# Loading the next tile's x in four column parts instead of one transfer

## The chip, the core and the metric

The kernel runs on one core of one Trainium2 chip. Its measure is the device time of one execution, in microseconds. Three runs of the kernel before gave 1346.71, 1346.90 and 1346.98 us (median 1346.9). The profile that is read here is of one further execution, which took 1346.46 us; the span from its first to its last instruction is 1344.6 us.

## The reference

The input is a batch of 4096 rows, each with 32 fields of 64 float32 numbers, and a weight matrix of 64 x 64 for each of the 496 pairs of fields (i, j) with i < j. For each pair, the vector of field i is multiplied by the pair's matrix, and the result is multiplied element by element by the vector of field j:

```
v_i = feature_emb[:, idx_i, :]
v_j = feature_emb[:, idx_j, :]
proj = jnp.einsum('bpe,pfe->bpf', v_i, W)
return proj * v_j
```

The output has 4096 x 496 x 64 float32 numbers, 520 MB; the input x has 33.6 MB, the weights 8.4 MB.

## The kernel before, in words

The batch is cut into 32 tiles of 128 rows. All weights are loaded once by SP at the start (line 174) and stay on the chip. For each tile the x rows (128 partitions x 2048 numbers, 8192 bytes a partition, 1 MB) are loaded into one of two buffers of `x_rows`. TensorE turns x, two fields at a time, into `x_turned` (the "turn", line 217: eight transposes for each half of the fields), ScalarE copies a turned half out of the matmul memory (line 195), and TensorE multiplies the turned fields by the weights (lines 252 and 260, the even and the odd field of a couple). VectorE multiplies each product by the x rows of field j and writes the result into `stage` (line 298). SP stores `stage` to the output (line 170).

The work of a tile is written out by hand as 21 steps of two sides each. A side is a **unit**, so a tile has 42 units; VectorE adds 1 to the semaphore `unit_done` after each. Four slots of the matmul memory are used in a ring of 44 places a tile: 42 units and two turns. The second half of a tile's own x is turned before step 6. The first half of the *next* tile's x is turned before step 18, which is before unit 36; TensorE waits there (line 271) until the next x has landed.

Seven stores leave a tile, each a group of fields, when units 7, 15, 19, 27, 35, 39 and 41 are done. A row of a partition has 30208, 26112, 9728, 22016, 17920, 13824 and 7168 bytes in them, in this order; they are called store 0 to store 6. Store 2 and store 6 share one place in `stage`, so VectorE, before it begins store 2's units (unit 16), waits until store 6 of the tile before has landed (line 296).

Two queues carry the transfers: SP's (the weights and the stores) and ScalarE's (x). ScalarE's instructions of a tile are, in order: wait until the tile before is done (line 202), ask for the next tile's x (line 203), copy the second half of this tile's x when it is turned (line 204), copy the first half of the next tile's x when it is turned (line 206). The names that the change touches are `load_x` (line 189), `tile` of ScalarE (line 198) and `x_landings` (line 161), the count that TensorE (lines 271 and 277) and VectorE (line 284) wait for.

Of the kernel before, what the change touches and what calls it, by code (L numbers as in the profile page):

```python
# [10 lines left out]
P = 128  # L11
BATCH, FIELDS, EMBED = 4096, 32, 64
# [42 lines left out]
UNITS = 2 * N  # L55
# [5 lines left out]
TURN_SECOND_BEFORE = 6  # L61
# [2 lines left out]
LAST_STEP_OF_FIRST = max(s for s in range(N) for side in STEPS[s] for p in side if p[0] // 2 < GROUPS // 2)  # L64
assert TURN_SECOND_BEFORE < FIRST_STEP_OF_SECOND and LAST_STEP_OF_FIRST < TURN_NEXT_BEFORE
SLOTS = 4
RING_A_TILE = UNITS + 2
assert RING_A_TILE % SLOTS == 0

# [36 lines left out]
def build(nc, x, wt, out):  # L106
    with ExitStack() as ctx:  # L107
        def sbuf(name, shape):
            return ctx.enter_context(nc.sbuf_tensor(name, shape, F32))

        def sem(name):
            return ctx.enter_context(nc.semaphore(name))

        w = sbuf("w", [P, W_COLS])
        x_rows = sbuf("x_rows", [P, 2, FIELDS * EMBED])
# [5 lines left out]
        x_landed = [sem(f"x_landed{b}") for b in range(2)]  # L121
# [7 lines left out]
        unit_done = sem("unit_done")  # L129
# [4 lines left out]
        def over_tiles(engine, tile):  # L134
            tile(0, 0, True, False)
            with engine.Fori(0, (TILES - 2) // 2) as n:  # L136
                tile(2 * n + 1, 1, False, False)
                tile(2 * n + 2, 0, False, False)
            tile(TILES - 1, 1, False, True)
# [5 lines left out]
        def slot_at(place):  # L145
            return slots[place % SLOTS]

        SECOND_PLACE = 2 * TURN_SECOND_BEFORE
        NEXT_PLACE = 2 * TURN_NEXT_BEFORE + 1
        FIRST_TURN_SLOT = slots[SLOTS - 1]  # L150

# [7 lines left out]
            return t * (16 * STORES_AT[place]) + 16 * STORE_PLACE[:k].count(place)  # L159

        def x_landings(t, buffer):
            return (t - buffer) * 8 + 16

        @block.sync
        def _(sp):
            def tile(t, buffer, first, last):
                for k in range(STORES):
                    sp.wait_ge(unit_done, t * UNITS + LAST_UNIT_OF_STORE[k] + 1)
                    a, n = STORE_START[k], STORE_COLS[k]
                    sp.dma_start(out[bass.ds(t * P, P), a:a + n], stage_of(k)).then_inc(stored[STORE_PLACE[k]], 16)  # L170

            for g in sorted(range(GROUPS), key=lambda g: FIRST_STEP_OF_GROUP[g]):
                a, n = GROUP_START[g], GROUP_PAIRS[g] * EMBED
                sp.dma_start(w[:, a:a + n], wt[:, a:a + n]).then_inc(w_landed[g], 16)
            over_tiles(sp, tile)

            for place in range(PLACES):
                sp.wait_ge(stored[place], 16 * STORES_AT[place] * TILES)
# [7 lines left out]

        @block.scalar
        def _(act):
            def load_x(t, buffer):
                act.dma_start(x_rows[:, buffer, :], x[bass.ds(t * P, P), :]).then_inc(x_landed[buffer], 16)  # L190

            def evacuate_turned(count, half, slot):
                act.wait_ge(half_turned, count)
                a = half * GROUPS // 2
                nc.scalar.activation(x_turned[:, a:a + GROUPS // 2, :],  # L195
                                     slot[:, :].rearrange("p (g b) -> p g b", b=P), COPY).then_inc(x_turned_ready, 1)

            def tile(t, buffer, first, last):
                if not last:
                    if not first:  # L200

                        act.wait_ge(unit_done, t * UNITS)
                    load_x(t + 1, 1 - buffer)
                evacuate_turned(2 * t + 2, 1, slot_at(SECOND_PLACE))
                if not last:
                    evacuate_turned(2 * t + 3, 0, slot_at(NEXT_PLACE))

            load_x(0, 0)
            evacuate_turned(1, 0, FIRST_TURN_SLOT)
            over_tiles(act, tile)  # L210

        @block.tensor
        def _(pe):
# [7 lines left out]
            def wait_for_slot(t, place, first, last):  # L221

                before = place - SLOTS
                if before == NEXT_PLACE and last:
                    before -= SLOTS
                if before == SECOND_PLACE:
# [38 lines left out]
            def tile(t, buffer, first, last):  # L265
                for p in range(N):
                    if p == TURN_SECOND_BEFORE:
                        wait_for_slot(t, SECOND_PLACE, first, last)
                        turn(buffer, 1, slot_at(SECOND_PLACE))
                    if p == TURN_NEXT_BEFORE and not last:  # L270
                        pe.wait_ge(x_landed[1 - buffer], x_landings(t + 1, 1 - buffer))
                        wait_for_slot(t, NEXT_PLACE, first, last)
                        turn(1 - buffer, 0, slot_at(NEXT_PLACE))
                    multiply(t, buffer, p, first, last)

            pe.wait_ge(identity_ready, 1)
            pe.wait_ge(x_landed[0], x_landings(0, 0))
            turn(0, 0, FIRST_TURN_SLOT)
            over_tiles(pe, tile)

        @block.vector
        def _(dve):
            def tile(t, buffer, first, last):
                dve.wait_ge(x_landed[buffer], x_landings(t, buffer))
                opened = set()
                for p in range(N):
                    for half in range(2):
                        multiplied = (even_multiplied, odd_multiplied)[half]
                        dve.wait_ge(multiplied, t * N + p + 1)  # L289
                        slot, col = slot_at(place_of(2 * p + half)), 0  # L290
                        for i, j, pairs in STEPS[p][half]:
                            k, n = STORE_OF_FIELD[i], pairs * EMBED
                            if k not in opened:
                                opened.add(k)
                                if not first or STORE_PLACE[k] in STORE_PLACE[:k]:
                                    dve.wait_ge(stored[STORE_PLACE[k]], stores_before(t, k))
                            a = (first_pair(i) + j - i - 1) * EMBED - STORE_START[k]
                            done = nc.vector.tensor_tensor(stage_of(k)[:, a:a + n], slot[:, col:col + n],  # L298
                                                           x_rows[:, buffer, j * EMBED:j * EMBED + n], MULT)
                            col += n  # L300
                        done.then_inc(unit_done, 1)

            over_tiles(dve, tile)
# [22 lines left out]
```

## Time and profile before

| What | Value |
|---|---|
| median of three runs | 1346.9 us |
| the profiled execution | 1346.46 us |
| its span | 1344.6 us |
| TensorE matmul busy | 1277.1 us (95% of the span) |
| VectorE busy | 1179.4 us (88%) |
| ScalarE busy | 66.8 us (5%) |
| mean rate of the transfers | 418 GB/s |
| granted TensorE clock, mean | 0.978 |

The busy share of TensorE is not work at its peak, since matmuls are pipelined and their ends are modelled. The transfers are drawn as 9 tenths or more busy in all but the last of the 40 slices of the span. The page's chain of work that ended last is 42% TensorE, 39% transfers and 12% VectorE. What a single stage waits for is seen only inside a tile.

### The profile page before, as it was taken

The numbers are of one execution on the slowest core, as the hardware profiler recorded it, in microseconds if no ns is written. First come the engines' busy times: TensorE is split into PE (matmuls) and PEld (weight loads), VectorE is DVE, ScalarE is ACT, GpSimd is POOL, SyncE is SP. The second block draws the span as 40 slices with busy tenths as digits, with TensorE's granted clock in tenths as the row PEclk, the third lists the DMA queues.
The fourth block names the chain that finished last, engine by engine and source line by source line (L and its number), as shares of the span: only waits on it lengthen the run. The fifth ranks groups of instructions, "written<-read, shape, count | busy, mean of one in ns | idle before, by whom it ended". The sixth has DMA issues, their size and how long they took to land.

```text
span 1344.6 us, 16055 instructions
## 1 busy us (share of the span) xinstructions
PE 1277.1 (95%) x5504; PEld 659.0 (49%) x5504; DVE 1179.4 (88%) x1504; ACT 66.8 (5%) x65; POOL 0.7 (0%) x6
## 2 busy tenths in 40 slices
PE   7999999999999999999999999999999999999994
PEld 3555454454445454554554554544455445554452
DVE  5999898998989989899898998998988989989895
ACT  0000000000000000000000000000000000000000
POOL 0000000000000000000000000000000000000000
PEclk9999999999999999999999999999999999999997
DMA  9999999999999999999999999999999999999998
GB/s 397 419 428 431 426 432 429 416 433 425 421 420 419 418 431 424 427 403 411 427 420 416 415 416 431 418 419 424 421 409 429 414 422 415 404 432 425 412 396 348
DMA packets 39177, 562.18 MB, mean 418 GB/s; under 512 B 4480, under 2 KB 4864, under 8 KB 10496
## 3 DMA queue, kind: packets, MB, share of 16 engines
q1 hardware_dynamic: 34560, 528.50, 93.7%
q10 hardware_dynamic: 4608, 33.56, 5.9%
q8 instruction: 6, 0.10, 0.0%
q14 instruction: 3, 0.02, 0.0%
HBM read 41.94 MB, written 520.09 MB: 418 GB/s over the span
## 4 chain that ended last, share of the span: by engine, by line
PE 42%; DMA 39%; DVE 12%; issue 5%; DVEq 0%; SPq 0%; ACT 0%
DMA out<-stage 38%; PE slot L252 23%; PE slot L260 17%; DVE stage L298 12%; PE slot L217 3%; DMA x_rows<-x 1%; SPq L170 0%; DVEq L289 0%; ACT x_turned L195 0%; DVEq L136 0%; DVEq L107 0%
## 5 line engine op out<-in xcount | busy, mean ns | idle before, releaser
L298 DVE TENSOR_TENSOR stage<-slot,x_rows 128x512 f32<-128x512 f32 (+15 forms) x1504 | 1179.4, 852 | 149.9 <-PE slot L252 98.8
L252 PE MATMUL slot<-w,x_turned 64*128 64x512 f32 (+5 forms) x2624 | 1086.6, 540 | 40.5 <-DVE stage L298 39.0
L260 PE MATMUL slot<-w,x_turned 64*128 64x512 f32 (+3 forms) x2368 | 976.2, 542 | 0.8
L260 PEld LDWEIGHTS slot<-w,x_turned 64*128 64x128 f32 x2368 | 398.8, 190 | 418.7 <-DVE stage L298 261.4
L252 PEld LDWEIGHTS slot<-w,x_turned 64*128 64x128 f32 x2624 | 418.8, 188 | 217.1 <-DVE stage L298 180.7
L195 ACT ACTIVATE x_turned<-slot 128x1024 f32<-128x1024 f32 x64 | 65.5, 1023 | 1235.0 <-PE slot L217 1235.0
L217 PE MATMUL slot<-identity,x_rows 128*128 128x128 f32 x512 | 70.8, 282 | 8.4 <-DMA x_rows<-x 8.4
L217 PEld LDWEIGHTS slot<-identity,x_rows 128*128 128x128 f32 x512 | 55.5, 142 | 31.7 <-DVE stage L298 18.9
L195 ACT ACT_TABLE_LOAD x1 | 1.3, 1283 | 1.2 <-PEq L319 1.2
L184 POOL TENSOR_SCALAR_AFFINE_SELECT identity<-identity 128x128 f32<-128x128 f32 x1 | 0.3, 293 | 0.2 <-POOL identity L182 0.2
L182 POOL MEMSET identity<- 128x128 f32 x1 | 0.2, 205 | 0.3 <-POOLq L319 0.3
L319 POOL MEMSET const-bfloat16-1.0<- 128x1 bf16 x1 | 0.1, 101 | 0.0
L319 POOL MEMSET const-uint8-127<- 128x1 uint8 x1 | 0.1, 101 | 0.0
L319 POOL MEMSET const-float32-0.0<- 128x1 f32 x1 | 0.1, 98 | 0.2 <-issue 0.2
L319 POOL MEMSET const-float32-1.0<- 128x1 f32 x1 | 0.1, 98 | 0.0
## 6 DMA issues: line engine op xcount, KB each, us to landing
out<-stage SPq DMA_DIRECT2D x32, 3776.0 KB, 18.5
out<-stage SPq DMA_DIRECT2D x32, 3264.0 KB, 18.6
out<-stage SPq DMA_DIRECT2D x32, 2752.0 KB, 16.8
out<-stage SPq DMA_DIRECT2D x32, 2240.0 KB, 19.0
out<-stage SPq DMA_DIRECT2D x32, 1728.0 KB, 18.0
out<-stage SPq DMA_DIRECT2D x32, 1216.0 KB, 17.1
x_rows<-x ACTq DMA_DIRECT2D x32, 1024.0 KB, 11.9
out<-stage SPq DMA_DIRECT2D x32, 896.0 KB, 17.8
```

Source lines behind the costliest of these rows:

```text
L182: nc.gpsimd.memset(identity[:, :], 0.0).then_inc(identity_zeroed, 1)
L184: nc.gpsimd.affine_select(out=identity[:, :], in_=identity[:, :], compare_op=NOT_EQUAL, fill=1.0, base=0, pattern=[[-1, P]], channel_multi ...
L195: nc.scalar.activation(x_turned[:, a:a + GROUPS // 2, :], slot[:, :].rearrange("p (g b) -> p g b", b=P), COPY).then_inc(x_turned_ready, 1)
L217: last = nc.tensor.transpose(slot[:, n * P:(n + 1) * P], x_rows[:, buffer, g * P:(g + 1) * P], identity[:, :])
L252: done = nc.tensor.matmul(even_slot[:, col:col + cols], x_turned[0:EMBED, i // 2, :], w[0:EMBED, wcol:wcol + cols], start=True, stop=True)
L260: done = nc.tensor.matmul(odd_slot[:, col:col + cols], x_turned[EMBED:P, i // 2, :], w[EMBED:P, wcol:wcol + cols], start=True, stop=True)
L298: done = nc.vector.tensor_tensor(stage_of(k)[:, a:a + n], slot[:, col:col + n], x_rows[:, buffer, j * EMBED:j * EMBED + n], MULT)
L319: nc = bacc.Bacc("TRN2", target_bir_lowering=False, num_devices=1)
```

## The change

The load of a tile's x is cut into four transfers of eight fields each (512 numbers, 2048 bytes a partition). The table `X_PART_AT = [0, 7, 14, 21]` says after how many units of the current tile the parts of the next tile's x are asked for. Each part adds 16 to the same semaphore, so that the count TensorE and VectorE wait for is four times as high: all four parts must have landed. The copy of the second turned half stands in ScalarE's order before the first part whose number is above `TURN_SECOND_BEFORE` (6), which is part 1.

```
+X_PARTS = 4
+X_PART_COLS = FIELDS // X_PARTS * EMBED
+X_PART_AT = [0, 7, 14, 21]
...
         def x_landings(t, buffer):
-            return (t - buffer) * 8 + 16
+            return ((t - buffer) * 8 + 16) * X_PARTS
...
-            def load_x(t, buffer):
-                act.dma_start(x_rows[:, buffer, :], x[bass.ds(t * P, P), :]).then_inc(x_landed[buffer], 16)
+            def load_x(t, buffer, part):
+                fields = slice(part * X_PART_COLS, (part + 1) * X_PART_COLS)
+                act.dma_start(x_rows[:, buffer, fields], x[bass.ds(t * P, P), fields]).then_inc(x_landed[buffer], 16)
...
             def tile(t, buffer, first, last):
-                if not last:
-                    if not first:
-                        act.wait_ge(unit_done, t * UNITS)
-                    load_x(t + 1, 1 - buffer)
-                evacuate_turned(2 * t + 2, 1, slot_at(SECOND_PLACE))
+                for part in range(X_PARTS):
+                    if X_PART_AT[part] > TURN_SECOND_BEFORE and X_PART_AT[part - 1] <= TURN_SECOND_BEFORE:
+                        evacuate_turned(2 * t + 2, 1, slot_at(SECOND_PLACE))
+                    if not last:
+                        if X_PART_AT[part] or not first:
+                            act.wait_ge(unit_done, t * UNITS + X_PART_AT[part])
+                        load_x(t + 1, 1 - buffer, part)
...
-            load_x(0, 0)
+            for part in range(X_PARTS):
+                load_x(0, 0, part)
```

ScalarE's rows for one tile inside the loop, before. `ISA` on line 190 is the wait for the tile before, the DMA is the load of x, and the two ACTIVATE are the copies of the two turned halves:

```order
L190 ISA [waits unit_done]
L190 DMA x_rows<-x 128x2048
L193 ISA
L195 ACTIVATE x_turned<-slot 128x1024 [waits half_turned]
L193 REGISTER_ALU
L195 ACTIVATE x_turned<-slot 128x1024 [waits half_turned]
```

The same tile after (the lines have moved by 5 to 7). Each DMA is one part:

```order
L196 ISA [waits unit_done]
L196 DMA x_rows<-x 128x512
L199 ISA
L201 ACTIVATE x_turned<-slot 128x1024 [waits half_turned]
L211 REGISTER_ALU
L196 ISA [waits unit_done]
L196 DMA x_rows<-x 128x512
L211 REGISTER_ALU
L196 ISA [waits unit_done]
L196 DMA x_rows<-x 128x512
L211 REGISTER_ALU
L196 ISA [waits unit_done]
```

Part 0 stands where the whole load stood. Parts 1, 2 and 3 stand behind the copy of the second half, each behind a wait of its own, and ahead of the copy of the next tile's first half.

ScalarE's rows at the start of the program, before, with the first tile's load and the second tile's:

```order
L190 DMA x_rows<-x 128x2048
L195 ACT_TABLE_LOAD
L195 ACTIVATE x_turned<-slot 128x1024 [waits half_turned]
L190 DMA x_rows<-x 128x2048
L195 ACTIVATE x_turned<-slot 128x1024 [waits half_turned] x2
```

And after:

```order
L196 DMA x_rows<-x 128x512 x4
L201 ACT_TABLE_LOAD
L201 ACTIVATE x_turned<-slot 128x1024 [waits half_turned]
L196 DMA x_rows<-x 128x512
L201 ACTIVATE x_turned<-slot 128x1024 [waits half_turned]
L196 DMA x_rows<-x 128x512 [waits unit_done] x3
L201 ACTIVATE x_turned<-slot 128x1024 [waits half_turned]
```

The first tile's x is asked for at once, in four transfers one after the other; the second tile's is spread over the first tile.

## Rows read from the trace of the kernel before

**Rows 1.** The page's DMA queues: packets, MB, share of 16 engines' time

```profile
q1 hardware_dynamic: 34560, 528.50, 93.7%
q10 hardware_dynamic: 4608, 33.56, 5.9%
```

**Rows 2.** Windows, three stretches: us, busy of five engines, PEclk, DMA share, GB/s

```profile
54.65:93.86 39.21, 39.19 (x174) 20.15 (x176) 36.82 (x48) 2.05 (x2) 0.00 (x0) 1.00 1.01 430
...
629.72:672.65 42.93, 40.82 (x175) 21.33 (x176) 36.83 (x48) 2.05 (x2) 0.00 (x0) 0.96 1.00 415
54.65:1248.81 1194.16, 1156.04 (x4990) 596.44 (x4992) 1068.81 (x1364) 59.36 (x58) 0.00 (x0) 0.98 1.00 421
```

**Rows 3.** Waits in total: engine line, waited for: us, times, longest

```profile
DVE stage L298 <- DMA out<-stage: 45.2, 29, 2.7
```

**Rows 4.** Timeline of VectorE and TensorE, 640 to 656: start, us, ..., idle before

```profile
648.03 4.08 DVE L298 TENSOR_TENSOR stage<-slot,x_rows 128x704 f32<-128x704 f32 x6 [2.11 <-DMA out<-stage]
653.94 1.16 DVE L298 TENSOR_TENSOR stage<-slot,x_rows 128x960 f32<-128x960 f32 x1 [1.83 <-PE slot L252]
...
648.98 1.12 PE L252 MATMUL slot<-w,x_turned 64*128 64x512 f32 x2 [1.88 <-DVE stage L298]
```

**Rows 5.** Windows, just after that wait

```profile
650.00:652.00 2.00, 2.00 (x7) 1.27 (x7) 2.00 (x4) 0.00 (x0) 0.00 (x0) 0.58 0.97 420
```

**Rows 6.** Timeline of ScalarE, one tile from 54.65

```profile
54.65 0.35 ACTq L190 DMA_DIRECT2D x_rows<-x  x1
65.31 1.02 ACT L195 ACTIVATE x_turned<-slot 128x1024 f32<-128x1024 f32 x1 [17.90 <-PE slot L217]
```

**Rows 7.** Timeline of SP, the same tile: stores 0, 1, 2 and 3

```profile
63.04 0.35 SPq L170 DMA_DIRECT2D out<-stage  x1
...
71.00 0.33 SPq L170 DMA_DIRECT2D out<-stage  x1
...
73.94 0.33 SPq L170 DMA_DIRECT2D out<-stage  x1
...
80.59 0.33 SPq L170 DMA_DIRECT2D out<-stage  x1
```

**Rows 8.** Timeline of TensorE and VectorE, the same tile, the next tile's turn

```profile
84.39 1.09 PE L217 MATMUL slot<-identity,x_rows 128*128 128x128 f32 x8
...
87.32 9.69 DVE L298 TENSOR_TENSOR stage<-slot,x_rows 128x960 f32<-128x960 f32 x14 [1.43 <-PE slot L252]
```

**Rows 9.** VectorE's groups by form: xcount, busy us, mean ns, idle before

```profile
L298 DVE TENSOR_TENSOR stage<-slot,x_rows 128x512 f32<-128x512 f32 x352 | 227.0, 680 | 1.5 <-PE slot L260 0.9 <-PE slot L252 0.2
...
L298 DVE TENSOR_TENSOR stage<-slot,x_rows 128x576 f32<-128x576 f32 x96 | 72.1, 751 | 2.0
```

**Rows 10.** The page's DMA issues: xcount, KB each, us to landing

```profile
x_rows<-x ACTq DMA_DIRECT2D x32, 1024.0 KB, 11.9
out<-stage SPq DMA_DIRECT2D x32, 896.0 KB, 17.8
```

**Rows 11.** Windows, behind the load of x asked for at 629.72

```profile
632.00:634.00 2.00, 2.00 (x10) 0.82 (x10) 2.00 (x3) 0.00 (x0) 0.00 (x0) 1.00 1.25 390
634.00:636.00 2.00, 2.00 (x9) 0.87 (x8) 2.00 (x2) 0.00 (x0) 0.00 (x0) 1.00 0.75 248
```

**Rows 12.** The chain that ended last, start of the program

```profile
0.74 7.48 DMA x_rows<-x
...
8.36 1.96 PE slot L217 x8
```

**Rows 13.** Timeline of VectorE and SP, their first product and first store

```profile
15.31 12.26 DVE L298 TENSOR_TENSOR stage<-slot,x_rows 128x1024 f32<-128x1024 f32 x12 [15.31 <-PE slot L252]
...
23.81 0.35 SPq L170 DMA_DIRECT2D out<-stage  x1
```

**Rows 14.** Timeline of SP, the last store

```profile
1329.33 0.33 SPq L170 DMA_DIRECT2D out<-stage  x1
```

**Rows 15.** Windows, near the end

```profile
1340.00:1342.00 2.00, 0.00 (x0) 0.00 (x0) 0.00 (x0) 0.00 (x0) 0.00 (x0) 0.50 0.06 25
```

## The prediction, made before the result was known

> **What bounds the kernel now.** I read the windows first, tile by tile, then the waits, then the timeline inside one tile. From one load of x to the next, a tile that waits for no transfer takes 39.21 us, at 430 GB/s [rows 2]. That is the pace of VectorE and TensorE together. The mean from 54.65 to 1248.81 is 1194.16 / 29 = 41.18 us a tile, at 421 GB/s and a DMA share of 1.00 [rows 2]: in the steady state the transfers are the bound, about 2 us a tile above what the engines need. The place where this shows is VectorE's wait at store 2 for store 6 of the tile before: 45.2 us in 29 waits [rows 3]. In the worst tiles it is 2.11 us; TensorE then idles 1.88 us, its granted clock falls to 0.58 of full speed (most of the stretch at 1.2 GHz), and VectorE waits 1.83 us more for a product [rows 4, 5]. Store 6 lands late (17.8 us for 896 KB [rows 10]) because all of x is queued beside it, and because one of the 16 DMA engines runs behind the others: near the end the share is 0.06, one sixteenth [rows 15].
>
> **What the change does, part by part.** Times are offsets from the tile's start, from the tile at 54.65, which waited for no transfer.
>
> When the parts are asked for. Part 0: +0. Part 1 stands behind the copy of the second half, which ends at 65.31 + 1.02 = +11.7 [rows 6]; so it goes at +11.7, not after 7 units (which would be a little before store 0, at +8.4 [rows 7]). Part 2 needs 14 units: store 1 (16 units) goes at +16.4 [rows 7], less one product of 576 and one of 512 columns, 0.75 + 0.68 [rows 9]: +14.9. Part 3 needs 21: store 2 (20 units) at +19.3, plus one of 512, 0.68: +20.0. ScalarE blocks in these waits, but its next copy comes at the turn, so nothing is queued behind them that is wanted sooner.
>
> When they are needed. TensorE turns the next x at 84.39, +29.7, and VectorE already waits 1.43 us behind the turn [rows 8]. So a late x delays VectorE one for one, and everything behind it.
>
> What a part costs. Queue q10 has 4608 packets [rows 1]: 32 loads of 128 rows and 16 closings, so one packet a row, eight rows an engine. In the change a row is 2048 bytes and x has 32 rows an engine. An engine moves 421 / 16 = 26.3 GB/s: 1.15 us for a row of store 0, 0.99 of store 1, 0.37 of store 2, 0.84 of store 3, 0.53 of store 5, 0.27 of store 6, 0.31 for 8192 bytes, 0.08 for 2048. Now the load at the start: 7.48 us [rows 12]; if x and weight rows (7936 bytes, 0.30) take turns, 8 x 0.61 = 4.9 are rows and 2.6 are fixed. In a tile it takes 11.9 [rows 10]: 2.6 fixed, 2.5 of own rows, 8 rows of stores 5 and 6 (say four of each) 3.2, and about 1.0 lost in 4 us at a mean of 319 GB/s where 430 is usual [rows 11]. That leaves 2.6 us of store rows already fetched ahead. The two landings agree with **one x row for one store row**, but since these rows are alike in size they agree nearly as well with half the bytes for each queue. This is the step I am least sure of.
>
> The Trainium skill's page "DMA: Bandwidth & Descriptors", section "Queues, rings and completion order", says that each DMA engine goes round robin between queue rows, packet by packet. The two landings agree with it; by it the forecast below stands, and by half the bytes each the second rival does.
>
> With turn about, a row of 2048 bytes must still let a whole store row pass. Part 1's first row moves about 4 us after it is asked for (the fixed part before it, 1.5, and the rows fetched ahead), at +15.7. Store 0, asked for at +8.4, has then about three rows left: 3 x (1.15 + 0.08) = 3.7, to +19.4. Here some five x rows slip through alone, since store 0's last row is fetched before store 1 comes. Then eight rows of store 1, 8 x 1.07 = 8.6, to +28.0, and eight of store 2, 8 x 0.45 = 3.6, to +31.6; the five are 0.4. So part 3's last row ends at about +32.0, and with 0.7 to confirm it has landed at +32.7, **3.0 us after the turn wants it**. If no row slips through, five more go beside store 3, 5 x 0.92 = 4.6: 7.2 us late. If parts are not held by rows, 0. I take 3.0, the case that the rows of a tile without backlog describe, and keep both ends.
>
> TensorE's idling of 3 us costs clock as well: between 0 and 1.83 - 0.17 = 1.7 us (the wait behind the slow clock, less an estimate of its usual size [rows 4]); I take 0.8, as part of the slow stretch lies beside VectorE's work. A tile becomes 39.2 + 3.0 + 0.8 = 43.0 us. The transfers need at most 41.2 in it, so VectorE's wait at store 2 (45.2 us) goes, and with it the bound by transfers; what is late next is x.
>
> Start. The first x now moves 32 rows an engine beside 32 weight rows (229 KB, 8.7 us, and 2.5 of x: 11.2) instead of 4.9: it lands 6.3 us later, and so does the first turn [rows 12]. VectorE's first product moves from 15.31 [rows 13] to 21.6.
>
> Sum: 21.6 + 31 x 43.0 + 39.2 for the last tile, which loads nothing, = 1393.8. Then the last store: now 1344.6 - 1329.33 = 15.3 us with a backlog [rows 14]; without one between 4.7 (2.6 fixed, 2.1 of bytes) and 15.3; I take 7.5, since store 5 lies just before it. Span 1401.3; around the span lie 1346.46 - 1344.6 = 1.9; so 1403.2 for the profiled execution, and 0.4 more for the median of the runs, which stands that much above it: **1404 us**, 4.2% slower.
>
> More packets: 24 more rows an engine and tile. No row of this profile shows what a row of 2048 bytes costs beyond its bytes. The ends are 0 and a row as long as one of 8192 bytes: 5.9% of 16 x 1344.6 us [rows 1] over 4096 rows is 0.31 us, 32 x (0.31 - 0.08) = 7.4 us a tile. I take 0.2, near the lower end, since 0.31 is just what 8192 bytes need at 26.3 GB/s, so little is fixed in it. I cost it at nothing here, because 1.8 us of the 43.0 are free on the engines. If that cover is gone (the second rival), it counts in full.
>
> **Rivals.**
>
> *Every row held.* No x row slips through: 7.2 us late, less what the emptier queue gives back, say 5.5, and 1.2 for the clock: 45.9 a tile, 31 x 2.9 = 90 more: 1494. For it: the slow engine always has a backlog. Against it: in a longer tile the store queue runs dry before store 0.
>
> *The parts are in time.* If the queues share bytes, or several small rows pass together, part 3 (asked for at +20.0) needs 2.6 + 2.6 + 1.25 and lands at +26.5, before the turn. Then the transfers stay the bound at 41.2 a tile; 0.2 a tile for packets, 6 us, and at the start 3 of the 6.3 us, as the weights cover the rest (DMA is busy with them until about 27 us; the first store now goes at 23.81 [rows 13]): 1346.5 + 9 = 1356.
>
> *Faster.* The parts are in time, and the lull after the load (1.0 us a tile, rows 11) goes because no megabyte arrives at once; with store 6 landing sooner, VectorE's wait and the slow clock go too. A tile is then 17.3 MB at 430 GB/s, 40.2 us: 31 x 1.0 = 31 gained, 9 lost: 1325. It needs part 3 to land by +29.7 and the slow engine not to be the bound; a share of 0.06 near the end [rows 15] speaks against the second.
>
> That the change doesn't do what it says holds in one place: part 1 goes at +11.7, which brings the three later parts closer together; it is in the sum.
>
> **How the numbers follow.** What a measurement of this kernel can tell from no change is about 0.2%, 2.7 us. Chances: forecast 0.56; every row held 0.12; in time and slower 0.20; faster 0.08; between those two, within 0.2%, 0.04. So slower 0.88, same 0.04, faster 0.08. The forecast's own spread, 1 to 4.5 us late and 0 to 1.7 of clock, is 1365 to 1470. The range reaches to the in-time case below and, above, to where about half of the case with every row held lies beyond it: 1351 to 1485.
>
> **What would show it.** In the profile after: a new group of waits of TensorE at the turn (line 226) for x, about 31 of 3 us each; VectorE's wait for `stage` near zero; the gap from the copy of the second half to the next part 0 longer by 3 to 4 us; a lower DMA share or rate (about 17.3 MB in 43 us, 403 GB/s); the first turn at about 14.7 us. If TensorE doesn't wait at the turn, turn about by rows was wrong, and the time lies near 1356 or below. If x is late and VectorE is not, the step from the turn to VectorE was wrong.

## The result, and the profile after

The changed kernel takes 1434.12 us (median of 4 runs, 1426.93 to 1440.93), the kernel before 1346.81 us (4 runs): the ratio is 1.065, with a 95% interval of 1.062 to 1.067. The profiled execution took 1434.48 us with a span of 1432.7 us. The loss is 87 us; 57 were forecast.

First the windows of the changed kernel, whose columns are those of [rows 2]: two tiles, each from one asking of part 0 to the next, and the long stretch that was read before:

```profile
549.73:589.98 40.25, 39.28 (x174) 20.20 (x176) 36.86 (x48) 2.05 (x2) 0.00 (x0) 1.00 0.92 378
...
589.98:638.29 48.31, 41.82 (x174) 21.76 (x176) 36.84 (x48) 2.05 (x2) 0.00 (x0) 0.89 0.95 401
...
54.65:1248.81 1194.16, 1101.54 (x4675) 570.02 (x4677) 997.50 (x1272) 56.34 (x55) 0.00 (x0) 0.95 0.95 396
```

The share of the transfers has fallen from 1.00 to 0.95 and their rate from 421 to 396 GB/s [rows 2]: they are no longer the bound. There are two kinds of tile. Of the 30 tiles that lie between two askings of part 0, the first is a case of its own: it begins before VectorE's first product, lasts 47.8 us, and TensorE waits only 1.7 us at its turn. Of the other 29, 12 are long (47.8 to 48.4 us), and 17 are short: 13 of 40.2 to 40.4 us and 4 of 41.9. The tile behind them holds the last turn for a next x, which is as late as in a long one. So 13 of the 30 turns behind the first are of the long kind. The long tiles stand alone, with one or two short ones between them. The undisturbed tile of before had 39.21 us [rows 2].

Where the two kinds differ is seen in the timeline of TensorE and VectorE around the turn of the next tile's x (start, duration, instruction, idle time before it and what ended that). The first two rows are of the short tile above, the next two of the long one, the last of another short tile. The lines of TensorE and VectorE have moved by 9: 217 is now 226, 252 is 261, 260 is 269 and 298 is 307.

```profile
580.49 1.09 PE L226 MATMUL slot<-identity,x_rows 128*128 128x128 f32 x8 [0.94 <-DVE stage L307]
583.42 9.70 DVE L307 TENSOR_TENSOR stage<-slot,x_rows 128x960 f32<-128x960 f32 x14 [2.44 <-PE slot L261]
...
626.25 1.96 PE L226 MATMUL slot<-identity,x_rows 128*128 128x128 f32 x8 [6.46 <-DMA x_rows<-x]
631.75 18.54 DVE L307 TENSOR_TENSOR stage<-slot,x_rows 128x960 f32<-128x960 f32 x23 [10.52 <-PE slot L261]
...
711.13 1.09 PE L226 MATMUL slot<-identity,x_rows 128*128 128x128 f32 x8 [1.13 <-DMA x_rows<-x]
```

In the long tile the turn comes at +36.27 us (626.25 - 589.98), 6.46 us after TensorE could have begun; VectorE idles 10.52 us, where it idled 1.43 before [rows 8]. That is 9.09 us more, and the tile is 9.10 us longer than 39.21. So the whole loss of the tile sits at the turn. In the short tile the turn comes at +30.76, about 1.0 later than the +29.74 of before [rows 8].

The row at 580.49 needs care: its wait of 0.94 us is put down to VectorE, the same wait at 711.13 to x. How long part 3 was under way decides. From asking to landing it took (view of the tile `x_rows`, the part 3 asked for at 569.63 in the short tile, then that of 609.87 in the long one):

```profile
DMA to landing us min/median/max: 10.7/10.7/10.7
...
DMA to landing us min/median/max: 16.3/16.3/16.3
```

569.63 + 10.7 = 580.3, just ahead of the turn at 580.49. So x comes late in the short tiles too, by about 1.0 us, and by about 6.5 in the long ones. The waits in total (engine, line, waited for: us, times, longest) therefore show less than all of it:

```profile
DVE stage L307 <- PE slot L261: 235.6, 97, 22.9
...
PE slot L226 <- DMA x_rows<-x: 105.8, 19, 15.9
```

VectorE's wait for store 6 [rows 3] is gone from this view. The 15.9 us are the first turn of the program.

Why x is so late in a long tile is seen in the single packets of x's queue, which the trace lists with their start and size. A part is 8 rows and one closing packet on each of the 16 DMA engines. In the long tile, 15 of part 3's 16 closings start between +30.1 and +30.7, the last at +35.7. After +30.8 only eight x rows start, as many as one engine has of a part. But for one pair they are 0.45 us apart beside store 2 (a row of each by the prediction's row times: 0.37 + 0.08) and then 0.9 beside store 3 (0.84 + 0.08). All 13 late turns look like this (in one of them a second engine ends 1 us behind the rest); in the short tiles all closings start by +30.5. The packets bear no engine's name; that the eight belong to one engine follows from their number and their spacing. So 15 engines have their x within 0.6 us of a short tile's, and one, which still has stores to work off, passes one x row for one store row. The count that TensorE waits for is full only when that one is through.

The clock takes a part as well. Windows of the wait in the long tile, of the stretch from the turn to VectorE's next product, and of two moments behind it, one at the end of the long tile and one in the tile that follows:

```profile
619.20:626.25 7.05, 0.59 (x3) 0.01 (x1) 1.96 (x4) 0.00 (x0) 0.00 (x0) 0.66 1.05 449
626.25:632.00 5.75, 5.75 (x19) 3.74 (x21) 0.25 (x1) 1.02 (x1) 0.00 (x0) 0.53 0.99 427
...
634.00:636.00 2.00, 2.00 (x19) 1.67 (x21) 2.00 (x3) 0.00 (x0) 0.00 (x0) 1.00 0.02 9
...
644.00:646.00 2.00, 1.99 (x9) 0.78 (x8) 2.00 (x3) 0.00 (x0) 0.00 (x0) 1.00 0.00 1
```

While TensorE idles for x, the granted clock falls (0.66), and for the next 5.75 us it is 0.53, nearly all at 1.2 GHz: the eight transposes take 1.96 us where they took 1.09 [rows 8], and from their start to VectorE's product pass 631.75 - 626.25 = 5.50 us instead of 87.32 - 84.39 = 2.93. So a long tile loses 6.5 us to x and 2.6 to the clock. The last two rows say something else: while TensorE and VectorE idled, the transfers went on (427 to 449 GB/s) until the stores were used up. Behind the turn the transfers stand still, twice for about 2 us. The x of the next tile then meets few stores (the transfers' view, median time from asking to landing, for the long tile and for the short one behind it):

```profile
x_rows<-x ACTq DMA_DIRECT2D x4, 256.0 KB, 12.7
...
x_rows<-x ACTq DMA_DIRECT2D x4, 256.0 KB, 7.9
```

The page's chain of work that ended last, by engine and then by line, and three of its pieces in the long tile (start, us, what):

```profile
PE 68%; DMA 20%; DVE 8%; issue 3%; ACTq 0%; DVEq 0%; ACT 0%
PE slot L261 32%; PE slot L269 30%; DMA x_rows<-x 20%; DVE stage L307 8%; PE slot L226 6%; ACTq L196 0%; ACT x_turned L201 0%; DVEq L305 0%; DVEq L112 0%
...
607.77 1.95 DVE stage L307 x3
609.87 16.26 DMA x_rows<-x
626.25 1.96 PE slot L226 x8
```

VectorE finishes the unit that lets part 3 be asked for, the part is under way for 16.26 us, the turn follows: the wait of VectorE for a store has become a wait of TensorE for x.

The start (timeline of TensorE and VectorE, their first instructions, and SP's last store):

```profile
15.95 1.94 PE L226 MATMUL slot<-identity,x_rows 128*128 128x128 f32 x8 [15.95 <-DMA x_rows<-x]
...
22.89 12.27 DVE L307 TENSOR_TENSOR stage<-slot,x_rows 128x1024 f32<-128x1024 f32 x12 [22.89 <-PE slot L261]
...
1420.86 0.33 SPq L175 DMA_DIRECT2D out<-stage  x1
```

The first turn came at 8.36 before [rows 12], VectorE's first product at 15.31 [rows 13]: 7.6 us later at each. From the last store to the end of the span pass 11.8 us (15.3 before [rows 14]).

### The profile page after: what moved, and what is told of

Read it like the earlier page. It is cut to its first block, busy times and chain, and to the rows that moved or that the text cites. A ratio compares the mean times of both kernels' runs of the same rounds, so it can differ in the third digit from the quotient of the medians.

```text
span 1432.7 us, 16421 instructions
## 1 busy us (share of the span) xinstructions
PE 1298.5 (91%) x5504; PEld 671.6 (47%) x5504; DVE 1179.0 (82%) x1504; ACT 66.8 (5%) x65; POOL 0.7 (0%) x6
## 4 chain that ended last, share of the span: by engine, by line
PE 68%; DMA 20%; DVE 8%; issue 3%; ACTq 0%; DVEq 0%; ACT 0%
PE slot L261 32%; PE slot L269 30%; DMA x_rows<-x 20%; DVE stage L307 8%; PE slot L226 6%; ACTq L196 0%; ACT x_turned L201 0%; DVEq L305 0%; DVEq L112 0%
## 5 line engine op out<-in xcount | busy, mean ns | idle before, releaser
L226 PE MATMUL slot<-identity,x_rows 128*128 128x128 f32 x512 | 85.9, 322 | 117.9 <-DMA x_rows<-x 105.8
L226 PEld LDWEIGHTS slot<-identity,x_rows 128*128 128x128 f32 x512 | 67.9, 164 | 143.3 <-issue 108.8
```

Of the source, the lines that this page charges most:

```text
L226: last = nc.tensor.transpose(slot[:, n * P:(n + 1) * P], x_rows[:, buffer, g * P:(g + 1) * P], identity[:, :])
```

## The experiments

Theory A throughout is the prediction's: where x and stores are queued on an engine, one x row passes for one store row, whatever their sizes. Each kernel is the changed one but for its diff, the last two the kernel before but for theirs; ratios are to the kernel before, measured on the same chip, with 95% intervals.

**All four parts at unit 0.** Are the small rows the loss, or when they are asked for?

```
-X_PART_AT = [0, 7, 14, 21]
+X_PART_AT = [0, 0, 0, 0]
```

(The copy of the second half then stands behind the four askings, as it stood behind the one before.)

> Four parts of eight fields each, but all four asked for at unit 0, ahead of the copy of the second half. Theory A (x rows and store rows take turns, one for one, so 24 small rows an engine asked for late are held by store rows up to the turn): the 32 rows start at about +4 us, pass beside the short rows of stores 5 and 6 and in the lull before store 0, and land by +25; TensorE waits for x at no turn of the loop; what stays is the start, about 7.6 us on the first landing, so 1350 to 1362 us. Rival B (a part is late because it is asked for late, whatever its rows): the same, 1350 to 1362. Rival C (it is the 2048-byte rows themselves that cost the transfers time, wherever they are put): stays above 1400 us.

1357.6 us, 1.0083 [1.0066, 1.0100]. The same rows, asked for at once, lose 11 us instead of 87. The waits:

```profile
DVE stage L306 <- DMA out<-stage: 49.0, 44, 2.0
...
PE slot L225 <- DMA x_rows<-x: 16.4, 2, 16.1
```

VectorE waits for store 6 again, as in [rows 3], and TensorE's wait for x is that of the program's start. Small rows in themselves are not the 87 us.

**Part 3 at 14.** If its late asking is what makes part 3 late, 4.9 us earlier should help.

```
-X_PART_AT = [0, 7, 14, 21]
+X_PART_AT = [0, 7, 14, 14]
```

> As the changed kernel, but part 3 is asked for at unit 14 with part 2, 4.9 us earlier. Theory A: part 3's rows queue behind part 2's eight rows, and both are held by store rows; only the 3 us in which no x moved between part 2 and part 3 can be won, in the late tiles alone: late by about 3 instead of 6.5, 1375 to 1410 us. Rival B (asked for too late): all 4.9 us are won, so the late tiles are late by under 2 and the others not at all, 1350 to 1375 us. Rival C: 1425 us or more.

1430.17 us, 1.0621 [1.0603, 1.0638]: 4 us below the change's median, a difference that is smaller than the spread of the change's own runs (1426.93 to 1440.93). Theory A's figure missed, and rival B fell. The time is one that rival C allowed (1425 or more), but the run with all parts at 0 rules that one out. Two tiles, and the time to landing of the last two parts in the first of them:

```profile
542.99:590.67 47.68, 41.04 (x175) 21.23 (x176) 36.82 (x48) 2.05 (x2) 0.00 (x0) 0.93 0.97 413
590.67:630.04 39.37, 39.27 (x175) 20.18 (x176) 36.83 (x48) 2.05 (x2) 0.00 (x0) 1.00 0.92 379
```

```profile
DMA to landing us min/median/max: 16.8/18.7/20.7
```

Asked for 4.3 us earlier after the tile's start (+15.6 instead of +19.89), the last part takes 20.7 us instead of 16.3 and lands at +36.3, where it was +36.2. The queue of x rows itself is the limit, and its line begins with part 1 at +10.87: parts 1, 2 and 3 are 24 rows an engine. Beside 8 rows each of stores 0, 1 and 2 they need, by the prediction's row times, 8 x (1.15 + 0.99 + 0.37) + 24 x 0.08 = 22.0, with 2.6 fixed 24.6, so +35.5. In this tile most engines are held, not one: 13 of the last part's 16 closings start between +35.2 and +35.8. Theory A was kept, on this reckoning made after the run; my expectation had counted from part 3's asking instead of from the head of the line. In the short tiles x is in time here, and they last 39.4 instead of 40.2.

**The same bytes at the same times in a quarter of the rows.** Parts of 32 batch rows with all fields: 8192 bytes a row, two rows an engine and part.

```
-                fields = slice(part * X_PART_COLS, (part + 1) * X_PART_COLS)
-                act.dma_start(x_rows[:, buffer, fields], x[bass.ds(t * P, P), fields])...
+                a = part * P // X_PARTS
+                act.dma_start(x_rows[a:a + P // X_PARTS, buffer, :],
+                              x[bass.ds(t * P + a, P // X_PARTS), :])...
```

> Four parts at the same four times, but each part is 32 batch rows with all 32 fields (8192 bytes a row, two rows an engine) instead of 128 rows with eight fields (eight rows an engine). Same bytes, same number of transfers, same moments. Theory A: part 3, asked for at about +19.9, needs 4.2 + 2 x 1.07 + 0.7 and lands at about +27, before the turn at +29.7; TensorE does not wait for x, the start costs nothing, 1335 to 1358 us. Rival B (late because asked for late): the waits of TensorE at the turn stay, 1415 to 1440 us. Rival C (small rows): 1335 to 1358 us as in A.

1358.37 us, 1.0088 [1.0071, 1.0105]. The late asking is the same, the lateness is gone (waits):

```profile
DVE stage L308 <- DMA out<-stage: 63.3, 56, 1.6
...
PE slot L227 <- DMA x_rows<-x: 15.0, 1, 15.0
```

The one wait left for x is the start, where few rows should have helped and did not; that is taken up at the end.

**Two halves instead of four quarters.** This asks for half of x after unit 14, as the run with part 3 at 14 did, but in 8 rows an engine instead of 16. The quarter that was asked for after unit 7 there goes at unit 0 here, so 8 rows an engine are asked for late in all, where there were 24.

```
-X_PARTS = 4
-X_PART_AT = [0, 7, 14, 21]
+X_PARTS = 2
+X_PART_AT = [0, 14]
```

> Two column parts of sixteen fields, rows of 4096 bytes, asked for at units 0 and 14. So half of x is asked for at about +14.9 us, which is what the run with the parts at 0, 7, 14 and 14 asked for then, but in 8 rows an engine instead of 16. Theory A (one x row for one store row, whatever their sizes): the 8 rows pass beside the 8 rows of store 1 in some 9 us and land by +28 to +30, in time or nearly: 1350 to 1375 us, tiles of 41.2 to 41.8 us. Rival H (what counts is how many bytes are asked for late, or the time of asking): as that run, 1420 to 1435 us, with late tiles of 48 us.

1352.64 us, 1.0046 [1.0029, 1.0063]. The late half took 13.7 us (asked for at +15.09, landed at +28.8), in time for a turn at +30.8, and VectorE waits for the stores again:

```profile
DVE stage L307 <- DMA out<-stage: 62.4, 57, 1.2
...
PE slot L226 <- DMA x_rows<-x: 11.5, 1, 11.5
```

Half of x, asked for 15 us into the tile, is no trouble by itself. Against the run with part 3 at 14 it saves 78 us, with a third of the late rows, but also with two thirds of the late bytes. The run that leaves bytes and times as they were is the one before, with parts of 32 batch rows. By the two together, the bytes or the late asking alone fall as the cause.

**Twice as many store rows.** Under theory A a store row of half the length holds an x row half as long.

```
-                    sp.dma_start(out[bass.ds(t * P, P), a:a + n], stage_of(k))...
+                    for c in (0, n // 2):
+                        sp.dma_start(out[bass.ds(t * P, P), a + c:a + c + n // 2],
+                                     stage_of(k)[:, c:c + n // 2])...
```

(The counts of `stored` are doubled.)

> As the changed kernel, x untouched, but every store is cut into two halves by columns, so that each store row is half as long (15104, 13056, 4864, 11008 ... bytes) and there are twice as many. Theory A (one x row waits for one store row, so the wait is as long as a store row): with every x row held, 24 x rows from +15.7 pass beside six rows of store 0 (0.58 + 0.08), sixteen of store 1 (0.50 + 0.08) and two of store 2, and x has landed at about +30, at the turn instead of 6.5 us behind it: 1352 to 1380 us. Rival E (x gets a small fixed share of the bytes, or is held until whole stores are through): no change or worse, 1425 to 1445 us.

1370.4 us, 1.0177 [1.0160, 1.0194]. x and its askings are the change's, and the 87 us have become 24 (waits):

```profile
DVE stage L309 <- DMA out<-stage: 60.3, 49, 1.4
...
PE slot L228 <- DMA x_rows<-x: 19.2, 3, 16.0
```

The length of the *other* queue's rows decides how late x is.

The Trainium skill's page "DMA: Bandwidth & Descriptors", section "Queues, rings and completion order", has each engine take turns between queues packet by packet, and drain a whole packet, typically of some 9 to 17 descriptors, before it switches. The turns agree with these runs (1434, 1370 and 1353 us). The size does not, and the measurement decides: here the turn passes after one row, as the spacing of the last eight x rows of the long tile shows.

**The wait at the turn taken away.** TensorE turns the first half of this tile's own x a second time, so that half of the products use the wrong x, and looks for the next x only at its second half's turn.

```
+                        pe.wait_ge(x_landed[buffer], x_landings(t, buffer))
...
-                        pe.wait_ge(x_landed[1 - buffer], x_landings(t + 1, 1 - buffer))
...
-                        turn(1 - buffer, 0, slot_at(NEXT_PLACE))
+                        turn(buffer, 0, slot_at(NEXT_PLACE))
```

> The parts are asked for as in the change. Only TensorE no longer waits for the next x at the turn: it turns the first half of this tile's own x again, so half of the products use the wrong x, and the work is the same in number; TensorE first looks for the x at the second half's turn, in the next tile. Theory A (the loss is the wait at the turn, with the slow clock behind it): no wait for x in the loop, and the transfers bind again at 41.2 to 41.6 us a tile; with the later start, 1352 to 1365 us. Theory C (the small rows themselves, or the later asking, slow the stores down): VectorE then waits for the stores instead, and the time stays above 1390 us.

1359.95 us, 1.0098 [1.0082, 1.0115]. A tile of it, and part 3's time to landing in that tile (asked for at 619.27):

```profile
598.43:639.91 41.48, 39.93 (x175) 20.17 (x176) 36.85 (x48) 2.05 (x2) 0.00 (x0) 1.00 1.00 416
```

```profile
DMA to landing us min/median/max: 15.4/15.4/15.4
```

x is as late as in a long tile of the change (landed at 634.7, +36.2), again by one engine (its closing starts at +35.7, the others' by +30.5), and no engine waits for it, since nobody wants it then. So the lateness costs its time only at the turn. And here, where no engine stops and the transfers never run dry (share 1.00), tiles all last 41.4 to 41.5 us in the steady state: no alternation. That agrees with its cause: a long tile empties the store queue, the late engine's too, and the next x passes through the gap on all of them.

**The start alone.** The first tile's x in one transfer.

```
-            for part in range(X_PARTS):
-                load_x(0, 0, part)
+            act.dma_start(x_rows[:, 0, :], x[bass.ds(0, P), :]).then_inc(x_landed[0], 16)
```

(The count for buffer 0 is 48 lower.)

> As the changed kernel, but the first tile's x is loaded in one transfer of 8192-byte rows, as before. Theory A: the first x lands at about 8 us instead of 15.8, the engines start 7.6 us earlier, and since the turn and not the transfers sets the pace, all of it is won: 1424 to 1429 us. Rival D (the start is covered by the weights and given back later): 1431 to 1437 us.

1432.17 us, 1.0632. The first turn is at 9.12 instead of 15.95, 6.8 us earlier. The next turn takes most of them (timeline of TensorE):

```profile
52.15 1.97 PE L225 MATMUL slot<-identity,x_rows 128*128 128x128 f32 x8 [5.53 <-DMA x_rows<-x]
```

In the change this turn came at 54.65, so 2.5 us are left here. At the end the median is 2.0 us lower, which is less than the change's own runs differ by. Theory A's figure (1424 to 1429) missed, and rival D's held.

**All parts at 0, and the first whole.** Both edits together, where the transfers bind.

> All four column parts asked for at unit 0, and the first tile's x in one transfer. No wait for x in the loop, so what is left against the kernel before is the price of 24 more rows an engine and tile, and against the run with all parts at 0 the price of the start. Theory A (the start's 6 to 7 us count where the transfers bind): 1348 to 1353 us, and the rest, 1 to 6 us, is the rows. Rival D (the start is given back, as in the run that changed the start alone): 1356 to 1359 us, so that all of the loss of some 10 us is the rows' or the loop's.

1353.42 us, 1.0052 [1.0035, 1.0069], 0.4 above theory A's range, and below rival D's. Against the run with all parts at 0, 4.2 us are the start, and 6.9 us stay against the kernel before, 0.2 a tile.

**The single load of before, moved.** Two runs asked what a later or differently queued load of one piece would do: before's one transfer asked for after unit 7, and before's one transfer on SP's queue, between store 6 and the next tile's store 0.

```
-                        act.wait_ge(unit_done, t * UNITS)
+                    act.wait_ge(unit_done, t * UNITS + 7)
```

> The kernel before with its one load of x of 8192-byte rows, but asked for when 7 units of the tile are done, ahead of the copy of the second half. Theory A: eight rows an engine from about +11.5, each held by a row of store 0 (1.15 + 0.31), land at about +24, before the turn; store 6 has no x beside it, so VectorE's wait at store 2 shrinks, but the slowest DMA engine still has about 41.2 us of work a tile: 1340 to 1350 us. Rival F (moving x away from stores 5 and 6 removes the wait and the slow clock and with them the bound): 1320 to 1335 us.

1365.02 us, 1.0132 [1.0115, 1.0149], slower than before by 18 us: both figures missed. Windows at a load asked for at 604.63:

```profile
604.00:606.00 2.00, 2.00 (x12) 0.88 (x9) 2.00 (x3) 0.00 (x0) 0.00 (x0) 1.00 0.87 260
606.00:608.00 2.00, 2.00 (x13) 1.43 (x12) 2.00 (x3) 0.23 (x1) 0.00 (x0) 1.00 0.85 245
```

The rate falls to 260 and 245 GB/s, deeper than behind the load of before [rows 11]. It falls as x starts: in the two windows ahead, 600 to 604, it was 428 and 408. The transfers were not idle before it, then; why a load of one piece costs more rate at this place stays open.

```
+                if not last:
+                    if not first:
+                        sp.wait_ge(unit_done, t * UNITS)
+                    sp.dma_start(x_rows[:, 1 - buffer, :], x[bass.ds((t + 1) * P, P), :])...
```

(ScalarE no longer asks for it.)

> The kernel before with its one load of x, asked for at the same moment but on SP's queue, behind store 6 and ahead of store 0. x rows then take no turns with store rows: they lie behind store 6, in the lull before store 0. Theory A: store 6 lands about 2.5 us sooner, VectorE's wait at store 2 (45 us) and the slow clock behind it shrink, x lands long before the turn; the transfers stay the bound, 1338 to 1347 us. Rival F: the bound goes with the wait, 1320 to 1335 us.

1348.11 us, 1.0012 [1.0003, 1.0022]: level with before, 1.1 us above theory A's range, and rival F fell. The long stretch reads as in [rows 2]:

```profile
54.65:1248.81 1194.16, 1154.80 (x4987) 597.92 (x4986) 1068.21 (x1359) 59.36 (x58) 0.00 (x0) 0.99 1.00 421
```

With x behind the stores, none of it beside them, VectorE's waits for stores sum to 55.9 us (45.2 before [rows 3]), where they were expected to shrink, and the pace is the same. So the 41.2 us a tile are the transfers' own pace here, not the order of x and stores. No run was faster than the kernel before.

## Why the prediction was right, and where it was wrong

The mechanism and the sign held: x becomes late at the turn, one x row passes for one store row, VectorE's wait for store 6 goes, and the transfers stop being the bound. That one engine of the 16 decides the long tiles stood in the first rival alone. The size was 31 us short, 1403.2 against 1434.48 for the profiled execution. By its own steps:

*When the parts are asked for.* Forecast +11.7, +14.9, +20.0; measured +10.87, +15.09, +19.89. The first is off because ScalarE asks for part 1 beside its copy, not behind it: in the long tile the copy ran from 600.63 to 601.65, and the asking stands at 600.85.

*"Here some five x rows slip through alone": wrong, and one lateness for all tiles with it.* It gave 3.0 us late in each tile. By the packets of x's queue, between +18.9 and +21.1, behind the last row of store 0 and ahead of most of store 1, about 14 of the 24 rows an engine of parts 1 to 3 pass in the short tile and 12 in the long one (mean of the 16 engines). Part 3's rows, which begin at +24.1 to +24.5 in the short tile, then take turns with stores 1 and 2: there x is 1.0 us late. In a long tile the one engine with a backlog of stores takes 16.3 us for part 3, and x is 6.5 late (the first rival's case, 7.2 there, and on one engine instead of all). Over the 30 turns behind the first the mean is (13 x 6.5 + 17 x 1.0) / 30 = 3.4. That the forecast's 3.0 lies near it is luck: it is near the mean of two cases of which neither was forecast. The rival had named the slow engine's backlog, and held it for all tiles; what gives the time back is the wait itself, in which the stores are worked off, and the run without that wait shows x late in every tile of a steady pace.

*The clock: too small.* 0.8 a tile was taken from bounds of 0 and 1.7. A long tile loses 2.6, a short one of 41.9 us about 1.7 (its granted clock was 0.65 from 668 to 672 us), the others 0.1: (13 x 2.6 + 4 x 1.7 + 13 x 0.1) / 30 = 1.4. The upper bound came from a wait of 1.88 us [rows 4]; a wait of 6.46 costs more.

*The tile: 43.0 forecast.* Between VectorE's first product and the last store lie 1420.86 - 22.89 = 1397.97 us; less 39.2 for the last tile, 31 tiles have 43.8 each. 31 x 0.8, some 26 us, are the main part of what was missing.

*The start.* 7.6 us later instead of 6.3, but as a term added in full it was wrong: undone, it leaves 2.5 us at the next turn where x is late there, and gives 4.2 at the end where the transfers bind.

*The tail.* 7.5 us were forecast from the last store to the end, 11.8 measured. 26 + 1.3 + 4.3 make the 31.

*More packets.* 0.2 us a tile was the value taken, between 0 and 7.4. The page has 6.5% of 16 x 1432.7 us for x, over 16384 rows 0.09 us each, where the bytes need 0.08: some 0.4 us an engine and tile, nearer to the 0.2 than to the upper end. And the run with all parts at 0 and the first whole loses 0.2 a tile in all. This step held.

*The rivals.* In time: the two-halves run is that case, at 1353, near its 1356. Faster: it needed the transfers not to be the bound when x is in time, and in each run with x in time VectorE waited for stores again, at 41.3 to 42.0 us a tile in the steady state.

Open: why sometimes one, sometimes two short tiles stand between two long ones, and what in the clock makes a short tile 41.9 instead of 40.3. The two go together: the four tiles of 41.9 are the first of the four pairs.

## What to carry to other kernels

When two queues share the DMA engines, count rows, not bytes: a load of n rows an engine that must pass beside a queue with a backlog needs about n of that queue's rows, so a load with a due time wants few and long rows, and asking for it earlier helps only if the head of its line moves. It has landed when the last of the engines is through, so one engine with a backlog is enough to make it late. A late load that stops the engines also drains the other queue, so look at several tiles in a row before a lateness is taken as the same in each, and add the clock behind the wait to its price.

## What the hardware showed that was not expected

Transfers to 32 partitions were slow here. In the run with parts of 32 batch rows, the first x landed at 15 us, although it had only 8 rows an engine. Its windows there, and then those of the changed kernel for the same time, and of the kernel before, whose x rows are as long as these but go to all 128 partitions:

```profile
2.00:4.00 2.00, 0.00 (x0) 0.00 (x0) 0.00 (x0) 1.09 (x1) 0.00 (x0) 1.00 0.86 246
...
6.00:14.00 8.00, 0.00 (x0) 0.00 (x0) 0.00 (x0) 0.00 (x0) 0.00 (x0) 1.00 1.03 239
```

```profile
8.00:10.00 2.00, 0.00 (x0) 0.00 (x0) 0.00 (x0) 0.00 (x0) 0.00 (x0) 1.00 1.03 424
```

```profile
6.00:8.00 2.00, 0.00 (x0) 0.00 (x0) 0.00 (x0) 0.00 (x0) 0.00 (x0) 1.00 0.99 416
```

239 GB/s against 424 and 416, at the same full share of the engines. The Trainium skill's page "SBUF — State Buffer", section "Door 1: The DMA port swizzle", says that a transfer to 32 partitions reaches 8 of 16 ports, with some 218 GB/s at most; the 239 are in line with it, as weights for all partitions move beside x. In the loop the four parts of the tile are spread over time, and nothing of it is seen in the pace.
